# Key softmax in 32 rows of 1,024 pixels instead of 64 rows of 512, and one packed image plane moved by a column

### What is the reference?

```python
def block_forward(x, ...):                                  # x: [32, 96, 32, 32], KEY_DIM 32, 8 heads
    queries = conv1x1_bn(x, wq, sq, bq).reshape(b, NUM_HEADS, KEY_DIM, hw)
    kv = conv1x1_bn(x, wkv, skv, bkv).reshape(b, KEY_DIM, hw)      # hw = 1024
    key = softmax(kv, axis=2)
    query = softmax(queries, axis=2)
    context = einsum('bkn,bdn->bkd', key, kv)
    attended = einsum('bkd,bhkn->bhdn', context, query).reshape(b, MQ, h, w)
    x = x + conv1x1_bn(relu(attended), wp, sp, bp)
    hdn = conv1x1_bn(x, w1, s1, b1)                         # 96 -> 384
    hdn = relu(depthwise_3x3(hdn, wdw) + bdw)
    return x + conv1x1_bn(hdn, w2, s2, b2)                  # 384 -> 96
...
# second block, untouched: 25 steps of a grouped 3x3 factorisation, then a token MLP
```

### What was edited?

The keys of an image now lie on 32 partitions, the two halves of pixels in two PSUM banks. The maximum, the copy and the exponential work on 32 rows of 1,024 elements; the small instructions that joined maxima and sums of the two halves go. The tile `kk` is 64 rows of 1,024 instead of 128 of 512, so four transposes of 128x128 become eight of 64x128, and the context's eight products read the same data at other places. The six matmuls of the keys write partitions 0 to 31 for both halves, one half after the other. Apart from that, the plane `xq` is filled with shifts 0 and 1 instead of 1 and 2, and its three convolution tiles read their window from column 1 instead of column 0; these matmuls keep their shapes and number.

```diff
--- before.py
+++ after.py
@@ -647,8 +647,8 @@
 
         x32 = [sb(f"x32_{p}", [CH + 1, PIX]) for p in (0, 1)]
         x16 = [sb(f"x16_{h}", [CH + 1, PIX], F16) for h in (0, 1)]
-        kk = sb("kk", [128, HALF]); kt = sb("kt", [128, 4, 128])
-        kmax = sb("kmax", [64, 1]); kother = sb("kother", [64, 1]); nkmax = sb("nkmax", [64, 1]); ksum = sb("ksum", [64, 1]); ksum1 = sb("ksum1", [32, 1]); ktotal = sb("ktotal", [32, 1]); krec = sb("krec", [32, 1])
+        kk = sb("kk", [64, PIX]); kt = sb("kt", [128, 8, 64])
+        kmax = sb("kmax", [32, 1]); nkmax = sb("nkmax", [32, 1]); ksum = sb("ksum", [32, 1]); krec = sb("krec", [32, 1])
         cs = sb("cs", [32, 32]); bd = [sb(f"bd{h}", [128, 128], F16) for h in (0, 1)]
         qm = sb("qm", [128, 8, HEADS], BF16)
         qe = sb("qe", [128, 8, HEADS, KD], BF16)
@@ -662,7 +662,7 @@
         xq = [[sb(f"xq{p}_{h}", [128, HW + 2, HW + 2], F16) for h in (0, 1)] for p in (0, 1)]
         xr = [[sb(f"xr{p}_{h}", [128, HW + 2, HW + 2], F16) for h in (0, 1)] for p in (0, 1)]
         ones16 = sb("ones16", [1, HW, HW], F16)
-        PACKED = [(xp, dy, 0, 128) for dy in range(3)] + [(xq, dy, 0, 128) for dy in range(3)] + [(xr, 0, 2, 96 + TAPS)]
+        PACKED = [(xp, dy, 0, 128) for dy in range(3)] + [(xq, dy, 1, 128) for dy in range(3)] + [(xr, 0, 2, 96 + TAPS)]
         hd32 = [sb(f"hd32_{i}", [128, HALF]) for i in (0, 1)]
         hd16 = [sb(f"hd16_{h}", [128, 6, HALF], F16) for h in (0, 1)]
         x2 = [sb(f"x2_{p}", [CH, HALF]) for p in (0, 1)]
@@ -749,7 +749,7 @@
             def pack(m, q, T, h):
                 need(e, (s_x1_hi, s_x1_lo)[h], 2 * m + 2)
                 plane = lambda t_, lo, hi: t_[q][h][lo:hi].rearrange("p r c -> p (r c)")
-                for dst, lo, hi, source, shift in ((xp, 96, 128, 0, 1), (xq, 0, 64, 32, 1), (xq, 64, 128, 32, 2), (xr, 0, 32, 0, 0), (xr, 32, 64, 0, HW + 2), (xr, 64, 96, 0, 2 * HW + 4)):
+                for dst, lo, hi, source, shift in ((xp, 96, 128, 0, 1), (xq, 0, 64, 32, 0), (xq, 64, 128, 32, 1), (xr, 0, 32, 0, 0), (xr, 32, 64, 0, HW + 2), (xr, 64, 96, 0, 2 * HW + 4)):
                     n_ = (HW + 2) * (HW + 2) - shift
                     e.dma_start(plane(dst, lo, hi)[:, 0:n_], plane(xp, source, source + hi - lo)[:, shift:shift + n_]).then_inc(s_packed[q][h], 16)
 
@@ -922,7 +922,7 @@
             def k_exp(m, q, T):
                 need(e, s_kcopy, m + 1)
                 need(e, s_kt_psum, m)
-                e.activation(kk[0:64, :], PA[0:64, 0, :], ACT.Exp, bias=nkmax[:, :], accum_out=ksum[:, :]).then_inc(s_kexp, 1)
+                e.activation(kk[0:32, :], PA[0:32, :, :].rearrange("p a b -> p (a b)"), ACT.Exp, bias=nkmax[:, :], accum_out=ksum[:, :]).then_inc(s_kexp, 1)
 
             @only
             def spread(m, q, T, r):
@@ -998,21 +998,18 @@
             @only
             def k_max(m, q, T):
                 need(e, s_kv, m + 1)
-                e.tensor_reduce(kmax[:, :], PA[0:64, 0, :], AX.X, ALU.max).then_inc(s_kmax, 1)
-                need(e, s_kmax, 3 * m + 1)
-                for h in (0, 1):
-                    e.tensor_scalar(kother[32 * h:32 * h + 32, :], kmax[32 - 32 * h:64 - 32 * h, :], -1.0, None, ALU.mult).then_inc(s_kmax, 1)
+                e.tensor_reduce(kmax[:, :], PA[0:32, :, :].rearrange("p a b -> p (a b)"), AX.X, ALU.max).then_inc(s_kmax, 1)
 
             @only
             def k_negate(m, q, T):
-                need(e, s_kmax, 3 * m + 3)
-                e.scalar_tensor_tensor(nkmax[:, :], kmax[:, :], -1.0, kother[:, :], ALU.mult, ALU.min).then_inc(s_nkmax, 1)
+                need(e, s_kmax, m + 1)
+                e.tensor_scalar(nkmax[:, :], kmax[:, :], -1.0, None, ALU.mult).then_inc(s_nkmax, 1)
 
             @only
             def k_copy(m, q, T):
                 need(e, s_kt_psum, m)
                 need(e, s_nkmax, m + 1)
-                e.tensor_copy(kk[64:128, :], PA[0:64, 0, :]).then_inc(s_kcopy, 1)
+                e.tensor_copy(kk[32:64, :], PA[0:32, :, :].rearrange("p a b -> p (a b)")).then_inc(s_kcopy, 1)
 
             @only
             def hidden_high(m, q, T, u):
@@ -1104,11 +1101,7 @@
             @only
             def k_inv(m, q, T):
                 need(e, s_kexp, m + 1)
-                e.tensor_copy(ksum1[:, :], ksum[32:64, :]).then_inc(s_krec, 1)
-                need(e, s_krec, 3 * m + 1)
-                e.tensor_tensor(ktotal[:, :], ksum[0:32, :], ksum1[:, :], ALU.add).then_inc(s_krec, 1)
-                need(e, s_krec, 3 * m + 2)
-                e.reciprocal(krec[:, :], ktotal[:, :]).then_inc(s_krec, 1)
+                e.reciprocal(krec[:, :], ksum[:, :]).then_inc(s_krec, 1)
 
             @only
             def k_place(m, q, T):
@@ -1120,7 +1113,7 @@
             def context_scale(m, q, T):
                 need(e, s_bd, 8 * m)
                 need(e, s_ctx, m + 1)
-                need(e, s_krec, 3 * m + 3)
+                need(e, s_krec, m + 1)
                 e.tensor_scalar(cs[:, :], PA[0:32, 1, 0:32], krec[:, :], None, ALU.mult).then_inc(s_cs, 1)
 
             @only
@@ -1230,9 +1223,9 @@
             def keys(m, q, T):
                 need(e, s_x_lo, m + 1)
                 need(e, s_a32, 4 * m)
-                for wp_, dp in PASSES:
-                    for h in (0, 1):
-                        mm = e.matmul(PA[KD * h:KD * h + KD, 0, :], wkvT[wp_][:, :], x16[dp][:, HALF * h:HALF * h + HALF], start=(wp_, dp) == (0, 0), stop=(wp_, dp) == (0, 1))
+                for h in (0, 1):
+                    for wp_, dp in PASSES:
+                        mm = e.matmul(PA[0:KD, h, :], wkvT[wp_][:, :], x16[dp][:, HALF * h:HALF * h + HALF], start=(wp_, dp) == (0, 0), stop=(wp_, dp) == (0, 1))
                 mm.then_inc(s_kv, 1)
 
             @only
@@ -1264,16 +1257,15 @@
                 need(e, s_kexp, m + 1)
                 need(e, s_kcopy, m + 1)
                 e.sem_inc(s_go, 1)
-                for n in range(4):
-                    mm = e.transpose(PA[:, 0, 128 * n:128 * n + 128], kk[:, 128 * n:128 * n + 128], ident[:, :])
+                for n in range(8):
+                    mm = e.transpose(PA[:, 0, 64 * n:64 * n + 64], kk[:, 128 * n:128 * n + 128], ident[0:64, 0:64])
                 mm.then_inc(s_kt_psum, 1)
 
             @only
             def context(m, q, T):
                 need(e, s_kt, m + 1)
                 for n in range(8):
-                    t_, h = n // 2, KD * (n % 2)
-                    mm = e.matmul(PA[0:KD, 1, 0:KD], kt[:, t_, h:h + KD], kt[:, t_, 2 * KD + h:3 * KD + h], start=n == 0, stop=n == 7)
+                    mm = e.matmul(PA[0:KD, 1, 0:KD], kt[:, n, 0:KD], kt[:, n, KD:2 * KD], start=n == 0, stop=n == 7)
                 mm.then_inc(s_ctx, 1)
 
             @only
```

### What did one profiled run look like?

The page is one execution under the profiler, slowest core; times in us unless marked ns, Lnnn a source line. Parts: engine busy times, 40 slices in busy tenths (PEclk is TensorE's granted clock), DMA queues, the critical chain, the costliest instruction groups (busy, mean ns, idle before and its releaser), DMA issues. The chain is left out here.

```text
span 6491.8 us, 228345 instructions
## 1 busy us (share of the span) xinstructions
PE 5992.2 (92%) x96819; PEld 3494.0 (54%) x96819; DVE 5290.4 (81%) x8009; ACT 3756.2 (58%) x5658; POOL 4722.1 (73%) x3268
## 2 busy tenths in 40 slices
PE   6999999999599999989999998999999999998898
PEld 3444444444355556555565555555565665565344
DVE  5676676766688888888888888888888888888677
ACT  3545555554266666656666655666665666665676
POOL 2444444444188888888888888888888888888577
PEclk9999999999799999999999999999999999999899
DMA  1111111111100000010000010000001000000322
GB/s 35 43 56 45 49 48 53 48 49 42 46 3 3 3 3 3 3 46 3 3 3 3 3 36 13 3 3 3 3 3 46 3 3 3 3 3 12 100 80 64
DMA packets 115659, 157.63 MB, mean 24 GB/s; under 512 B 30513, under 2 KB 79953, under 8 KB 114769
## 3 DMA queue, kind: packets, MB, share of 16 engines
q1 hardware_dynamic: 114768, 144.37, 7.8%
HBM read 53.67 MB, written 52.79 MB: 16 GB/s over the span
## 5 line engine op out<-in xcount | busy, mean ns | idle before, releaser
L323 ACT ACTIVATE nn_yy<-nn_P 128x612 f32<-128x612 f32 x1200 | 817.0, 681 | 1612.7 <-DVE nn_P L379 1594.6
L445 PE MATMUL nn_P<-nn_hh,fw_w 64*64 64x256 f16 x38400 | 1530.9, 273 | 216.4 <-DVE nn_nl L390 107.4
L291 POOL TENSOR_TENSOR nn_hf<-nn_hf,nn_sr 128x512 f32<-128x512 f32 (+1 forms) x800 | 1439.8, 1820 | 155.1 <-DVE nn_sr L412 155.1
L302 POOL TENSOR_TENSOR nn_hl<-nn_hf,nn_hh 128x512 f16<-128x512 f32 (+1 forms) x768 | 1266.9, 1650 | 312.4 <-ACT nn_hh L335 304.1
L445 PEld LDWEIGHTS nn_P<-nn_hh,fw_w 64*64 64x64 f16 x38400 | 1017.5, 106 | 831.1 <-issue 661.9
L452 PE MATMUL nn_P<-nn_nh,nn_w 64*64 64x512 f16 x19200 | 1316.1, 379 | 77.3 <-DVE nn_nl L390 8.8
L379 DVE SCALAR_TENSOR_TENSOR nn_P<-nn_P,nn_xs 128x612 f32<-128x612 f32 x1200 | 960.9, 801 | 229.0 <-PE nn_P L445 205.2
L385 DVE TENSOR_TENSOR nn_P<-nn_P,nn_nh 128x612 f32<-128x612 f32 x1200 | 960.6, 801 | 212.4 <-ACT nn_nh L328 206.0
L445 PE MATMUL nn_P<-nn_hl,fw_w 64*64 64x256 f16 x19200 | 992.7, 270 | 5.1 <-issue 4.7
L390 DVE SCALAR_TENSOR_TENSOR nn_nl<-nn_P,nn_nh 128x612 f16<-128x612 f32 x1200 | 952.8, 794 | 34.4
L328 ACT ACTIVATE nn_nh<-nn_yy 128x612 f16<-128x612 f32 x1200 | 856.2, 714 | 37.9
(11 more groups left out here) (225 smaller groups left out, 7757.5 us busy)
## 6 DMA issues: line engine op xcount, KB each, us to landing
xn_scratch<-at_xb SPq DMA_DIRECT2D x128, 114.8 KB
nn_xs<-xn_scratch SPq DMA_DIRECT2D x48, 306.0 KB, 3.0
at_x<-in_x SPq DMA_DIRECT2D x32, 384.0 KB, 3.8
x_scratch<-at_x SPq DMA_DIRECT2D x64, 192.0 KB, 2.1
h_scratch<-nn_hf SPq DMA_DIRECT2D x48, 256.0 KB, 2.9
ml_xt<-x_scratch SPq DMA_DIRECT2D x32, 384.0 KB, 4.2
ml_ht<-h_scratch SPq DMA_DIRECT2D x128, 96.0 KB
out<-ml_ot SPq DMA_DIRECT2D x64, 192.0 KB, 3.3
```

The costliest lines, as they stand in the source:

```text
L291: e.tensor_tensor(hf[c][:, g, :], hf[c][:, g, :], sr[c][:, :].unsqueeze(1).broadcast_to((128, g.stop - g.start, A_COLS)), ALU.mult).then_i ...
L302: e.tensor_tensor(hl[c][:, g, :], hf[c][:, g, :], hh[c][:, g, :], ALU.subtract).then_inc(h_lo[n], 1)
L323: e.activation(half(yy[k % RING][:, :]), Pv[k % 2], ACT.Ln).then_inc(logged, 1)
L445: return pe.matmul(out[:, 0:AC, rows_y] if near else out[:, 1:BC, rows_y], w1[rows, wp, a, 1 if near else 0, k, cols], (hh, hl)[dp][u][row ...
```

### How fast was the old version?

| | |
|---|---|
| median of 3 runs | 6491.98 us (6488.53 to 6493.58) |
| the profiled execution's own time | 6493.58 us |
| its span | 6491.8 us |
| TensorE matmul busy | 5992.2 us, 92% |
| VectorE busy | 5290.4 us, 81% |
| GpSimd busy | 4722.1 us, 73% |
| ScalarE busy | 3756.2 us, 58% |
| mean granted clock of TensorE | 0.988 of full speed |

### Faster or slower?

The kernel now needs 0.94% more time.

The changed kernel takes 6551.24 us (median of 6 runs, 6542.64 to 6558.43) against 6489.58 us for the kernel before on the same chip: ratio 1.0094, 95% interval 1.0081 to 1.0106, or 61.7 us slower. The profiled execution took 6551.87 us, its span 6550.1 us, 58.3 us more than before.

A forecast was written before the change was run, and what follows sets the result against it. The prediction took TensorE's order in the attention stage as the bound; keys and transposes, with the wait hidden or small, summed to 0.75 to 0.8 us for 32 images, 24 to 25 us, so 6517 us, range 6508 to 6535 us.

The forecast's parts named there:

- direction: Whole kernel: slower after the change, chance 0.92; same 0.06, faster 0.02.
- The bound: Attention stage: TensorE busy throughout at full clock, VectorE about 30% free and ScalarE half, so additions to TensorE's order count.
- The keys: Keys matmuls on TensorE: both halves use the same columns and cannot pair, adding 0.65 us per image.
- The window of xq: Convolution matmuls reading xq at an odd column: shapes kept, nothing counted; slower reads in 54 matmuls per image were the upper tail.
- The transposes: Eight transposes with half the moving columns take between 0.44 and 0.88 us, against 0.44 for four; 0.1 us more taken.
- The wait on VectorE's clamp: Before the centring matmul: clamp some 1.4 us later, matmul 0.65 us; wait just stays hidden or costs 0.1 to 0.2 us.
- Maximum and copy: On VectorE, each grows from 0.68 us to about 1.2 us.
- five small instructions: On VectorE, five small instructions of 0.15 us go.

### Why was the prediction wrong?

The change cost 61.7 us (6489.58 to 6551.24 us; ratio 1.0094, 1.0081 to 1.0106). The prediction said 6517 us, 6508 to 6535 us. Its direction and its bound were right, two terms of the sum were not.

**The main cause.** Between 200 and 1600 us, nearly the whole attention stage, TensorE has no idle time, before or after, so what is added to its list there is paid in full. An image's period grew by 1.74 us, from 49.60 to 51.34, and over 32 images the stage grew by 55.1 us, in three parts: the largest, 0.72 us, from the plane xq's window at an odd column, 0.65 us from the keys, 0.37 us from the transposes. With the xq part alone the kernel took 20 us more (ratio 1.0032, 1.0019 to 1.0044), with the keys part (layout and transposes) alone 33.7 us more (1.005, 1.0033 to 1.0066). The two add up to 53.7 us, inside the interval of the whole (52.6 to 68.8 us). The 3.2 us that the profiled execution lost behind the attention stage are within the scatter of that rest, which took 4748.0 to 4760.8 us in the eight kernels profiled. In the first 100 us TensorE is busy for only 48 us, and the odd window costs nothing there: with the xq part alone the fourth image's keys start no later than before (181.07 us against 181.66), and the stage grew by 20.8 us, not by 32 times 0.72.

**The bound: right.** The prediction took TensorE's order as what sets the stage and VectorE's and ScalarE's slack as enough. After the change TensorE is busy for 200.00 of 200 us between 1400 and 1600 us, at full clock.

**The keys: right in mechanism and size.** It expected 0.65 us per image, since two halves on different output columns ran side by side and would not on the same ones. The step grew from 0.75 to 1.40 us. With the keys part alone, but the second half's output on partitions 32 to 63, the six took 0.76 us again and the stage ended 20.4 us earlier than with shared columns. This is what the Trainium skill's page "TensorEngine Tiling (Array Packing)", section "Key Properties", states: different tiles of the array can load weights and multiply in parallel. The trace agrees, with 0.75 against 1.40 us for six matmuls of the same shape.

**The window of xq: the step that failed.** The prediction counted nothing for it, because shapes and number of the matmuls stayed the same and no row showed a window at an odd column; it kept the possibility only as an upper tail, and its range ended before that: with the largest value for each other term it reaches 6533 us, and 23 us for the window would have gone on top. The runs showed 13 ns for each of the 54 matmuls of an image on this plane (392 ns in the records instead of 379 to 380), 0.72 us per image, 23 us if all 32 images paid it and 20 us as measured. With all three planes at an odd column and the DMA fills unchanged, every convolution matmul went to 392 ns and the kernel took 52 us more, so the start column is the cause and not the fill. That every window before stood at an even column (0, 0 and 2) was in the diff and the listing: a setting that no row covers deserved its own term and a wider range.

**The transposes: mis-sized.** It took 0.1 us per image, out of bounds of 0 and 0.44; they cost 0.37, or 9 us more in all than its sum had. The eight take 0.64 us to the next start instead of 0.44, and 0.1 us more passes ahead of them and 0.08 us behind. The narrow transposes alone, in the kernel before, cost 11 us (1.0019, 1.0009 to 1.0029) with the same gaps, so these belong to the transposes and not to a late exponential. The same section of the Trainium skill's page "TensorEngine Tiling (Array Packing)" says that changing the tiling mode drains TensorE. The trace agrees in that the first weight load of the 64-row transposes starts 0.30 us after the matmul ahead of them, while that of the 128x128 ones starts with it, and that about 0.1 us goes by ahead of the narrow ones and none ahead of the wide; that the drain is the reason was not tested apart.

**The wait on VectorE's clamp: not there.** It allowed 0.1 to 0.2 us for VectorE's clamp ahead of the centring matmul, which would come 1.4 us later relative to the keys. The clamp came only 0.8 us later (7.68 us after the keys' start instead of 6.88) and the centring matmul 0.80 us later, partly through the slower xq matmuls, so the reserve stayed at 1.0 us. Maximum and copy did grow by 0.53 us each, but two small instructions less ahead of the clamp gave back 0.45 us with their gaps, and the instruction on `xm` between maximum and copy took 0.62 us instead of 1.07 us; why it did is open. The prediction also counted five small instructions that go; four went. VectorE's busy time per image hardly changed, 34.8 and 34.4 us.

**The range.** Its lower end doesn't follow from its own bounds: the keys' 0.65 us with nothing for transposes and wait gives 6513 us, not 6508 us. The measured time lies above the upper end, so this decided nothing.

### What carries over to other kernels?

Where TensorE is saturated, ask of every matmul in a change not only how many columns it moves but at which fp16 column its window rows start, and on which columns of the array it writes; shape and count alone didn't give the price here. Two products with few output rows ran side by side here when their outputs lay on different partitions (0.75 against 1.40 us for six), so folding them onto the same partitions to save small VectorE work can cost TensorE more than it saves. Replacing four wide transposes by eight narrow ones also paid for gaps at the ends of the group, most of the 0.37 us.

### What did the runs show of the hardware?

- A 512-column fp16 matmul whose moving operand is a window of 16 rows of 32 columns took 13.3 ns longer when the window started at column 1 than at column 0 or 2 (1.68 us over 126 matmuls), at the full granted clock. Divided by the 16 rows of the window that is 0.83 ns, an estimate from this figure; that the price is paid per row isn't shown. Other columns, row lengths and element sizes weren't run.
- Key matmuls (97 rows, 32 output columns, 512 moving columns) of two halves on different columns of the array overlap even when three of one half stand ahead of three of the other: 0.77 us to the next group, 0.75 us when they alternate, 1.40 us on the same columns.
- Eight 64x128 fp32 transposes move as many columns in all as four 128x128 ones, but take 0.20 us more to the next start (0.64 instead of 0.44), and 0.37 us more with what is lost ahead and behind. Their starts lie 0.062 us apart, those of the 128x128 ones 0.108 us.
